# A two-layer graph network on one core: input, middle rows and denominators transposed in two 64-row halves, scores and probabilities in two buffers, and a new order of the work

## The chip, the core and the metric

The kernel runs on one core of one Trainium2 chip. TensorE (PE in the profile) multiplies matrices and transposes; each of its multiplications has a weight load of its own (PEld). VectorE (DVE), ScalarE (ACT) and GpSimd (POOL) do the rest, and SyncE (SP) issues the transfers. Each engine works through a list of its own in order and waits on semaphores. The metric is device microseconds of one launch; the kernel before took 604.53 us in the median of three runs (603.29 to 607.27).

## The reference

Thirty-two graphs of 256 nodes with 256 features pass two layers that share one adjacency matrix:

```python
h = relu(layernorm(x))
q, k, v = heads(h @ Wq.T + bq), heads(h @ Wk.T + bk), heads(h @ Wv.T + bv)   # 8 heads of 32
attn = softmax(where(adj == 0, -inf, q @ k.T / sqrt(32)))
x = x + merge(attn @ v) @ Wo.T + bo
h = relu(layernorm(x))
x = x + deg * (h @ Wi.T + b) + adj @ (h @ Wj.T)
```

Everything is fp32.

## The kernel before, in words

A graph's 256 tokens lie as two blocks of 128 partitions. The weights are split once into a high and a low fp32r part, and a product of two matrices is the sum of three passes, so that a projection (`by_feature`, `by_token`) is 12 matmuls of 128x256. The operands are split as well: ACT writes the high part while it reads the product out of PSUM, DVE the low part from the same PSUM bank.

One graph takes these steps. DVE takes the statistics of x (`statistics_1`), POOL the inverse root and the normalised rows (`rsqrt_1`, `norm_1`), PE transposes them (`turn_input`, L576) and projects queries, keys and values. PE makes the scores in two halves of four heads (`scores`, L624). For each head DVE adds the mask and takes row minima (`row_minima`, L381, scores arrive negated), ACT the exponentials with their sums (`exps`, L290), PE transposes the probabilities (`turn_probs`, L645, four calls of two heads), ACT copies them (`copy_probs`, L299) and PE weighs the values (`weigh`, L657). The inverse sums are spread over 32 columns per head, transposed by PE (`turn_denominators`, L666), copied by ACT and multiplied in by DVE (`normalise`). Then come the output projection (`project_out`), the residual (`add_input`, L494), its statistics (`statistics_2`, L398 to L408), root and normalised rows on POOL (`rsqrt_2` L238, `norm_2` L246), their transposition (`turn_hidden`, L576), the projections `neighbours` and `own`, and `aggregate` with the adjacency matrix.

A transposition on PE is a matmul with the identity. `turn` (L573) does a 128x128 block in one instruction over all 128 rows of the array; `turn_probs` does the same block in two, each over 64 of the rows (`rows_g`), which land in two PSUM banks.

The order of the work is written out by hand. Each engine has a function `step` that lists the tasks of one step and the graph each belongs to: `at(-2)` is the graph two behind the step's number. `pipeline` calls it for a few steps with numbers, then for two steps in a loop on registers, then with numbers to the end, so that in the middle one step is one graph's worth of work on every engine. All eight PSUM banks are shared out by a table (`S_ps`, `T_ps` and the line below them), and PE waits before it writes a bank until its last reader is done (`bank_read`). A task's own inputs are waited for with one semaphore each: `turn_hidden` waits for `xn2_ok`, which `norm_2` sets.

Of the kernel before, what the change touches and what calls it, by code (L numbers as in the profile page):

```python
# [12 lines left out]
P = 128  # L13
# [4 lines left out]
def graph_layers(nc, x, qk_weights, other_weights, biases, bias_rows, adjacency, ident, out):  # L18
# [13 lines left out]
    with ExitStack() as ctx:  # L32
# [31 lines left out]
        def two(name, shape, dt=F32):  # L64
# [7 lines left out]
        HT = two("HT", [P, 2, FC, N], F32R)  # L72
# [4 lines left out]
        SM = sb("SM", [P, H, TT, N])  # L77
        PR = sb("PR", [P, H, TT, N])
# [5 lines left out]
        PT = sb("PT", [P, H // 2, 2, 2 * N])  # L84
# [10 lines left out]
        MIB = two("MIB", [P, TT, D])  # L95
        OUT = two("OUT", [P, TT, D])
# [3 lines left out]
        S_ps = [banks[:, i] for i in (5, 0, 1, 4, 1, 2, 3, 0)]  # L100
        T_ps = [banks[:, 4:6:1], banks[:, 0:2:1], banks[:, 6:8:1], banks[:, 2:4:1]]
        HT_ps, Q_ps, K_ps, V_ps, R_ps, O_ps, Y_ps, GT_ps, MJ_ps, MI_ps, A_ps = (
            banks[:, i] for i in (7, 7, 3, 2, 6, 6, 5, 5, 1, 4, 2))
# [13 lines left out]
        rs2_ok, xn2_ok, x1b_ok, pe_passed, dve_mv1, dve_mv2 = (  # L117
            sem(n) for n in ("rs2_ok", "xn2_ok", "x1b_ok", "pe_passed", "dve_mv1", "dve_mv2"))
# [7 lines left out]
        AHEAD, BEHIND = 3, 4  # L126
# [9 lines left out]
        def pipeline(eng, step):  # L136
            def at_number(g):
                return lambda k: (g + k, (g + k) // 2, (g + k) % 2) if 0 <= g + k < B else None

            def at_register(i, base):  # L140
                return lambda k: (2 * i + (base + k), i + (base + k) // 2, (base + k) % 2)

            first = 8
# [23 lines left out]
        def _(sp):  # L167
# [23 lines left out]
            def store(n, half, p):  # L191
                sp.wait_ge(out_ok, n + 1)
                sp.dma_start(out_t[n], OUT[p][:]).then_inc(stored[p], N_DMA)

            def step(at):
                run(store, at(-4))
                run(load_residual, at(-2))
                run(load_x, at(+3))
# [7 lines left out]
        def _(pool):  # L206
# [3 lines left out]
            def rsqrt_1(n, half, p):  # L210
                pool.wait_ge(st1_ok, n + 1)
                pool.tensor_tensor(rs1[p][:], ve1[p][:], minus_half[:], ALU.pow).then_inc(rs1_ok, 1)  # L212
# [23 lines left out]
            def rsqrt_2(n, half, p):  # L236
                pool.wait_ge(st2_ok, n + 1)
                pool.tensor_tensor(rs2[p][:], ve2[p][:], minus_half[:], ALU.pow).then_inc(rs2_ok, 1)  # L238
# [19 lines left out]
            def step(at):  # L258
                run(rsqrt_2, at(-4))
                run(norm_2, at(-4))  # L260
                run(rsqrt_1, at(+0))
                run(add_out_bias, at(-3))
                run(norm_1, at(+0))
                run(attended_lo, at(-3))
                run(add_deg_bias, at(-3))
# [5 lines left out]
        def _(act):  # L271
# [11 lines left out]
            def exps(n, half, p, h):  # L283
                act.wait_ge(min_ok, H * n + h + 1)

                wait(act, t_mm, H // 2 * (n - 1) + h // 2 + 1)
                if h == 0:
                    wait(act, rd_ok, n - 1)
                for t in range(TT):
                    last = act.activation(PR[:, h, t], SM[:, h, t], ACT.Exp, scale=-1.0,  # L290
# [3 lines left out]
            def copy_probs(n, half, p, u):  # L294
                if u % 2 == 0:

                    wait(act, o_mm, FC * (n - 1) + u // 2 + 1)
                act.wait_ge(t_mm, H // 2 * n + u + 1)
                act.activation(PT[:, u], T_ps[u].rearrange("p g h n -> p g (h n)"), ACT.Copy).then_inc(pt_ok, 1)  # L299

            def input_hi(n, half, p):
# [3 lines left out]
                act.activation(HT[p][:, 0], HT_ps, ACT.Relu).then_inc(hthi_ok, 1)  # L305

            def q_hi(n, half, p):
# [5 lines left out]
                last.then_inc(qhi_ok, 1)  # L313

            def k_hi(n, half, p):
# [6 lines left out]
                if is_first(n):  # L322
                    other_weights_hi()

            def copy_denominators(n, half, p):
# [3 lines left out]
                act.activation(RS[:], R_ps, ACT.Copy).then_inc(r_ok, 1)  # L329
# [7 lines left out]
            def hidden_hi(n, half, p):  # L337
# [3 lines left out]
                act.activation(GT[p][:, 0], GT_ps, ACT.Relu).then_inc(gthi_ok, 1)  # L341
# [7 lines left out]
            def step(at):  # L349
                run(exps, at(-3), 5)  # L350
                run(exps, at(-3), 6)
                run(exps, at(-3), 7)
                run(k_hi, at(-2))
                run(copy_probs, at(-3), 0)
                run(copy_probs, at(-3), 1)
                run(copy_probs, at(-3), 2)
                run(copy_denominators, at(-3))
                run(copy_probs, at(-3), 3)
                run(input_hi, at(-1))
                run(hidden_hi, at(-4))  # L360
                run(exps, at(-2), 0)
                run(exps, at(-2), 1)
                run(exps, at(-2), 2)
                run(attended_hi, at(-3))
                run(exps, at(-2), 3)
                run(q_hi, at(-1))
                run(neighbours_hi, at(-4))
                run(exps, at(-2), 4)
# [5 lines left out]
        def _(dve):  # L374
            def row_minima(n, half, p, h):
                dve.wait_ge(s_mm, FC * n + h // HC + 1)

                wait(dve, exp_ok, H * (n - 1) + h + 1)
                stand_alone(dve, dve_passed)
                for t in range(TT):  # L380
                    last = dve.tensor_tensor_reduce(  # L381
                        out=SM[:, h, t], in0=S_ps[h][:, t], in1=mask[:, t], scale=1.0, scalar=3e38,
# [13 lines left out]
            def statistics(n, p, src, bn, mv, ve, bn_sem, mv_sem, ok, free=None):  # L396
# [9 lines left out]
                last.then_inc(mv_sem, 1)  # L406
                dve.wait_ge(mv_sem, n + 1)
                dve.tensor_scalar(ve[p][:], mv[p][:, :, 1], LN_EPS, None, ALU.add).then_inc(ok, 1)  # L408

            def statistics_1(n, half, p, early=False):  # L410
# [5 lines left out]
                statistics(n, p, X, bn1, mv1, ve1, dve_bn1, dve_mv1, st1_ok)  # L416
# [34 lines left out]
            def input_lo(n, half, p):  # L451
                dve.wait_ge(hthi_ok, n + 1)
                relu_lo(HT[p], HT_ps, ht_ok)

            def q_lo(n, half, p):
                dve.wait_ge(qhi_ok, n + 1)
                biased_lo(Q[p], Q_ps, bq_s, qlo_ok)

            def k_lo(n, half, p):
                dve.wait_ge(khi_ok, n + 1)  # L460
                biased_lo(K[p], K_ps, bk_s, klo_ok)
                if is_first(n):
                    other_weights_lo()
# [32 lines left out]
            def statistics_2(n, half, p):  # L496
                dve.wait_ge(x1_ok, n + 1)
                statistics(n, p, X1, bn2, mv2, ve2, dve_bn2, dve_mv2, st2_ok)

            def hidden_lo(n, half, p):  # L500
                dve.wait_ge(gthi_ok, n + 1)
                relu_lo(GT[p], GT_ps, gt_ok)
# [13 lines left out]
            def add_aggregate(n, half, p):  # L516
# [4 lines left out]
                dve.tensor_tensor(OUT[p][:], A_ps, MIB[p][:], ALU.add).then_inc(out_ok, 1)  # L521

            def step(at):
                run(denominators, at(-3))
                run(k_lo, at(-2))
                run(copy_v, at(-2))
                run(row_minima, at(-2), 0)
                run(row_minima, at(-2), 1)
                run(row_minima, at(-2), 2)
                run(input_lo, at(-1))  # L530
                run(row_minima, at(-2), 3)
                run(hidden_lo, at(-4))
                run(row_minima, at(-2), 4)
                run(normalise, at(-3))
                run(row_minima, at(-2), 5)
                run(row_minima, at(-2), 6)
                run(row_minima, at(-2), 7)
                run(statistics_1, at(+1))
                run(neighbours_lo, at(-4))
                run(q_lo, at(-1))  # L540
                run(add_own, at(-4))
                run(add_input, at(-3))
                run(statistics_2, at(-3))
                run(add_aggregate, at(-4))
# [5 lines left out]
        def _(pe):  # L550
# [8 lines left out]
            def by_feature(dst, w, src, mm):  # L559
                for c in range(FC):  # L560
                    for n, (k, u, v) in enumerate((k, u, v) for k in range(FC) for u, v in PASSES):
                        last = pe.matmul(dst[:, c], w[:, u, k, P * c:P * c + P], src[:, v, k],  # L562
# [3 lines left out]
            def by_token(dst, src, w, mm):  # L566
                for t in range(TT):
                    for n, (k, u, v) in enumerate((k, u, v) for k in range(FC) for u, v in PASSES):
                        last = pe.matmul(dst[:, t], src[:, u, k, P * t:P * t + P], w[:, v, k],  # L569
# [3 lines left out]
            def turn(dst, src, mm):  # L573
                for c in range(FC):
                    for t in range(TT):
                        last = pe.transpose(dst[:, c, P * t:P * t + P], src[:, t, P * c:P * c + P], idn[:])  # L576
                last.then_inc(mm, 1)

# [7 lines left out]
            def turn_input(n, half, p):  # L586
                pe.wait_ge(xn1_ok, n + 1)
                bank_read(n, ((pt_ok, -2, 2, 4),), ((ht_ok, -1), (qlo_ok, -1)))
                turn(HT_ps, XN[p], ht_mm)

            def project_q(n, half, p):
# [3 lines left out]
                bank_read(n, ((ht_ok, 0),), ((pt_ok, -2, 2, 4), (qlo_ok, -1)))  # L595
                by_feature(Q_ps, wq, HT[p], q_mm)

            def project_k(n, half, p):
# [3 lines left out]
                bank_read(n, ((min_ok, -1, 6, 8),), ((klo_ok, -1), (pt_ok, -2, 3, 4)))  # L602
                by_feature(K_ps, wk, HT[p], k_mm)

            def project_v(n, half, p):
# [3 lines left out]
                bank_read(n, ((out_ok, -3),), ((min_ok, -1, 5, 8), (pt_ok, -2, 3, 4), (v_ok, -1)))  # L609
                by_token(V_ps, HT[p], wv, v_mm)  # L610

            def scores(n, half, p, c):
# [3 lines left out]
                if c == 0:  # L616
                    bank_read(n, ((pt_ok, -1, 1, 4),), ((gt_ok, -3), (mib_ok, -3), (min_ok, -1, 0, 8), (min_ok, -1, 1, 8), (min_ok, -1, 2, 8), (min_ok, -1, 3, 8), (min_ok, -1, 4, 8), (min_ok, -1, 7, 8), (mj_ok, -3), (x1_ok, -2)))
                else:
                    bank_read(n, ((min_ok, 0, 2, 8), (pt_ok, -1, 3, 4)), ((klo_ok, 0), (min_ok, -1, 4, 8), (min_ok, -1, 5, 8), (min_ok, -1, 6, 8), (min_ok, -1, 7, 8), (mj_ok, -3), (out_ok, -3), (pt_ok, -1, 1, 4), (v_ok, 0)))
# [8 lines left out]
            def turn_probs(n, half, p, u):  # L628
                pe.wait_ge(exp_ok, H * n + 2 * u + 2)
                if u == 0:  # L630
                    bank_read(n, ((mib_ok, -2), (x1_ok, -1)), ((gt_ok, -2), (min_ok, 0, 0, 8), (min_ok, 0, 3, 8), (pt_ok, -1, 0, 4)))
                elif u == 1:
                    bank_read(n, ((min_ok, 0, 7, 8), (mj_ok, -2)), ((min_ok, 0, 1, 8), (min_ok, 0, 2, 8), (min_ok, 0, 4, 8), (pt_ok, -1, 1, 4)))
# [127 lines left out]
```

## Time and profile before

| | |
|---|---|
| profiled execution | 603.58 us, its span 601.3 us |
| runs | 603.29, 604.53, 607.27 us |
| PE busy | 576.8 us (96%), granted clock 0.985 over the span |
| ACT, DVE busy | 510.2 us (85%), 498.0 us (83%) |
| POOL busy | 327.6 us (54%) |
| PE on the chain that ended last | 92% of the span |

Times in rows are microseconds from the span's start. The profile records the start of every instruction; the end of a matmul is modelled, so the distance of two starts tells more of PE than a duration does. The remark in square brackets at the end of a row is the time that the engine stood idle before it and what ended that. A row with xN merges N instructions of one line.

### The profile page before, as it was taken

The page shows a single profiled execution, that of the slowest core. Times are in us where ns is not written, and L with a number is a line of the kernel's source. Part 1 is how long each engine was busy: PE and PEld are TensorE (multiplying, and loading weights), DVE is VectorE, ACT ScalarE, POOL GpSimd, SP SyncE. Part 2 cuts the span into 40 slices and gives each one's busy share as a digit, 9 for nine tenths or more (in the row PEclk, how much of TensorE's full clock was granted, in tenths as well). Part 3 has the DMA queues.
Part 4 walks back from the last instruction along what each step waited for, and adds up shares of the span by engine and source line. Part 5 has one row for each costly group of instructions (what it writes and reads, how often), then busy time and mean ns, then how long its engine had stood idle before and what let it go on. Part 6 is the DMA issues. An engine that isn't in the chain of part 4 may idle for free.

```text
span 601.3 us, 22133 instructions
## 1 busy us (share of the span) xinstructions
PE 576.8 (96%) x7600; PEld 504.6 (84%) x7600; DVE 498.0 (83%) x1871; ACT 510.2 (85%) x1447; POOL 327.6 (54%) x293
## 2 busy tenths in 40 slices
PE   7679999999999999999999999999999999999965
PEld 7658899888888988888998888898888889988854
DVE  5868888988888898888889888888988888888841
ACT  2789888998888899888889988889998888899840
POOL 5226655556656555665655566665556656553451
PEclk9889999999999999999999999999999999999996
DMA  7110111111111101111110111111011111100110
GB/s 232 45 38 19 40 53 55 34 40 56 52 39 48 52 29 40 52 52 39 49 52 26 43 52 52 36 51 52 23 47 52 54 42 50 38 18 21 38 37 35
DMA packets 28685, 28.33 MB, mean 47 GB/s; under 512 B 1760, under 2 KB 28512, under 8 KB 28640
## 3 DMA queue, kind: packets, MB, share of 16 engines
q1 hardware_dynamic: 28640, 27.73, 14.7%
q8 instruction: 28, 0.46, 0.3%
q14 instruction: 17, 0.14, 0.1%
HBM read 19.34 MB, written 8.39 MB: 46 GB/s over the span
## 4 chain that ended last, share of the span: by engine, by line
PE 92%; DVE 3%; issue 1%; ACT 1%; DMA 1%; POOL 0%; POOLq 0%; SPq 0%; DVEq 0%
PE banks L569 31%; PE banks L562 16%; PE banks L645 12%; PE banks L657 11%; PE banks L624 10%; PE banks L576 5%; PE banks L702 5%; PE banks L666 3%; DMA bias_cols<-in_biases 1%; ACT PR L290 1%; DVE bn L398 0%; DVE K L392 0%; DVE SM L381 0%; DVE X L494 0%; POOLq L32 0%
## 5 line engine op out<-in xcount | busy, mean ns | idle before, releaser
L290 ACT ACTIVATE PR<-SM,MN 128x256 f32<-128x256 f32 x512 | 253.1, 505 | 0.0
L381 DVE CUSTOM_DVE_ANT_0 SM<-banks,mask 128x256 f32<-128x256 f32 x512 | 185.5, 419 | 16.1 <-PE banks L624 15.8
L299 ACT ACTIVATE PT<-banks 128x1024 f32<-128x1024 f32 x128 | 124.2, 1026 | 13.7 <-PE banks L645 12.3
L256 POOL TENSOR_TENSOR X1B<-X,deg_bias 128x512 f32<-128x512 f32 x32 | 41.3, 1289 | 127.4 <-DVE X L494 127.4
L290 ACT ACTIVATION_READ_ACCUMULATOR PR<-SM,MN 128x1 f32 x512 | 100.9, 197 | 0.0
L233 POOL TENSOR_TENSOR OT<-OF,OT 128x512 fp32r<-128x512 f32 x32 | 41.3, 1290 | 101.7 <-ACT OT L335 101.7
L246 POOL TENSOR_SCALAR XN<-X,mv,rs 128x256 f32<-128x256 f32 x64 | 82.1, 1287 | 8.1 <-POOL rs L238 8.1
L645 PE MATMUL banks<-idn,PR 64*128 64x64 f32 x2048 | 79.7, 226 | 0.2
L645 PEld LDWEIGHTS banks<-idn,PR 64*128 64x128 f32 x2048 | 70.0, 139 | 11.1 <-issue 6.0
L220 POOL TENSOR_SCALAR XN<-X,mv,rs 128x256 f32<-128x256 f32 x64 | 77.8, 1224 | 0.7 <-POOL rs L212 0.7
L624 PEld LDWEIGHTS banks<-K,Q 32*128 32x128 f32 x1536 | 50.6, 186 | 22.2 <-issue 15.6
L657 PE MATMUL banks<-PT,V 128*32 128x256 f32 x1024 | 68.3, 385 | 0.0
L624 PE MATMUL banks<-K,Q 32*128 32x256 f32 x1536 | 63.6, 296 | 4.9 <-issue 3.0
L562 PEld LDWEIGHTS banks<-HT,w_q 128*128 128x128 f32 x384 | 47.2, 192 | 14.9 <-issue 14.8
L569 PE MATMUL banks<-w_v,HT 128*128 128x256 f32 x384 | 53.4, 287 | 2.6 <-DVE w_v L443 2.6
L562 PE MATMUL banks<-HT,w_q 128*128 128x256 f32 x384 | 53.5, 290 | 2.2 <-DVE HT L387 2.2
L329 ACT ACTIVATE RS<-banks 128x512 f32<-128x512 f32 x32 | 19.1, 598 | 40.9 <-PE banks L666 40.9
L569 PE MATMUL banks<-w_j,GT 128*128 128x256 f32 x384 | 52.2, 286 | 1.5 <-DVE GT L387 1.4
L569 PE MATMUL banks<-w_i,GT 128*128 128x256 f32 x384 | 51.9, 285 | 0.0
L569 PE MATMUL banks<-w_o,OT 128*128 128x256 f32 x384 | 50.5, 281 | 1.4 <-issue 1.4
L398 DVE BATCH_NORM_STATS2 bn<-X 128x6 f32<-128x256 f32 x128 | 48.0, 417 | 4.6 <-DMA X<-in_x 3.5
L569 PEld LDWEIGHTS banks<-w_v,HT 128*128 128x128 f32 x384 | 46.9, 188 | 4.9 <-DVE w_v L443 2.8
(64 smaller groups left out, 1013.1 us busy)
## 6 DMA issues: line engine op xcount, KB each, us to landing
X<-in_x SPq DMA_DIRECT2D x32, 256.0 KB, 2.6
XB<-in_x SPq DMA_DIRECT2D x32, 256.0 KB, 2.8
out<-OUT SPq DMA_DIRECT2D x32, 256.0 KB, 2.1
other_raw<-in_other_weights SPq DMA_DIRECT2D x1, 1024.0 KB, 7.6
qk_raw<-in_qk_weights SPq DMA_DIRECT2D x1, 512.0 KB, 3.9
adj_both<-in_adjacency SPq DMA_DIRECT2D x1, 512.0 KB, 4.8
rows<-in_bias_rows SPq DMA_DIRECT2D x1, 384.0 KB, 8.0
idn<-in_ident SPq DMA_DIRECT2D x1, 64.0 KB, 3.9
```

The costliest lines, as they stand in the source:

```text
L220: last = pool.tensor_scalar(XN[p][:, t], X[p][:, t], mv1[p][:, t, 0:1], rs1[p][:, t:t + 1], ALU.subtract, ALU.mult)
L233: pool.tensor_tensor(OT[p][:, 1], OF[p][:], OT[p][:, 0].bitcast(F32), ALU.subtract).then_inc(ot_ok, 1)
L246: last = pool.tensor_scalar(XN2[p][:, t], X1[p][:, t], mv2[p][:, t, 0:1], rs2[p][:, t:t + 1], ALU.subtract, ALU.mult)
L290: last = act.activation(PR[:, h, t], SM[:, h, t], ACT.Exp, scale=-1.0, bias=MN[p][:, h, t:t + 1], accum_out=DEN[p][:, h, t:t + 1])
L299: act.activation(PT[:, u], T_ps[u].rearrange("p g h n -> p g (h n)"), ACT.Copy).then_inc(pt_ok, 1)
L381: last = dve.tensor_tensor_reduce(out=SM[:, h, t], in0=S_ps[h][:, t], in1=mask[:, t], scale=1.0, scalar=3e38, op0=ALU.add, op1=ALU.min, ac ...
L398: last = dve.bn_stats(bn[p][:, t], src[p][:, t])
L562: last = pe.matmul(dst[:, c], w[:, u, k, P * c:P * c + P], src[:, v, k], start=(n == 0), stop=(n == FC * len(PASSES) - 1))
L569: last = pe.matmul(dst[:, t], src[:, u, k, P * t:P * t + P], w[:, v, k], start=(n == 0), stop=(n == FC * len(PASSES) - 1))
L624: last = pe.matmul(S_ps[HC * c + a][:, t], Q[p][rows_a, u, c, P * t:P * t + P], K[p][rows_a, v, c], start=(i == 0), stop=(i == len(PASSES) ...
L645: last = pe.transpose(T_ps[u][:, g, h % 2, at_col:at_col + P // 2], PR[rows_g, h, t, P * k:P * k + P], idn[rows_g, rows_g])
L657: last = pe.matmul(O_ps[HD * a:HD * a + HD, c].rearrange("p (t g i) -> p t g i", t=TT, g=2), V[p][:, k, HD * h:HD * h + HD], PT[:, h // 2] ...
```

## The change

- The transpositions of the input, of the middle rows and of the denominators are done like those of the probabilities, in two instructions of 64 rows for each block (`turn_halves`), with the result in halves of two banks. The transposed input `HT` keeps its tokens in that order (halves first); queries are written back in natural order by the matmul's output pattern, keys and values stay in the new order, and the adjacency matrix is handed over with its columns in it. `hidden_lo` becomes two DVE instructions, one per half.
- `SM` goes: DVE writes masked scores into `PR`, ACT takes exponentials in place. `PR` and `PT` get two buffers; `MIB` and `OUT` are put where the raw weights lay.
- The addition of the small constant to the variance (`ve`) moves from DVE to POOL, with a wait of POOL on itself behind it.
- All step lists and the bank table are new; a graph is spread over one more step.

```diff
-        SM = sb("SM", [P, H, TT, N])
-        PR = sb("PR", [P, H, TT, N])
+        PR = two("PR", [P, H, TT, N])
-        S_ps = [banks[:, i] for i in (5, 0, 1, 4, 1, 2, 3, 0)]
+        S_ps = [banks[:, i] for i in (4, 0, 2, 3, 6, 4, 5, 7)]
...
+        HT_ps, R_ps, GT_ps = (halves(i) for i in (2, 6, 4))
...
             def rsqrt_2(n, half, p):
                 pool.wait_ge(st2_ok, n + 1)
+                stand_alone(pool, pool_passed)
+                pool.tensor_scalar(ve2[p][:], mv2[p][:, :, 1], LN_EPS, None, ALU.add).then_inc(ve2_ok, 1)
+                pool.wait_ge(ve2_ok, n + 1)
                 pool.tensor_tensor(rs2[p][:], ve2[p][:], minus_half[:], ALU.pow).then_inc(rs2_ok, 1)
...
-            def turn(dst, src, mm):
+            def turn_halves(dst, src, mm):
                 for c in range(FC):
                     for t in range(TT):
-                        last = pe.transpose(dst[:, c, P * t:P * t + P], src[:, t, P * c:P * c + P], idn[:])
+                        for g in range(2):
+                            rows_g = slice(P // 2 * g, P // 2 * g + P // 2)
+                            last = pe.transpose(dst[:, g, P // 2 * (TT * c + t):P // 2 * (TT * c + t + 1)], src[rows_g, t, P * c:P * c + P], idn[rows_g, rows_g])
...
             def step(at):
-                run(turn_probs, at(-3), 2)
-                run(project_v, at(-2))
...
+                run(project_v, at(-3))
+                run(turn_hidden, at(-5))
+                run(turn_probs, at(-4), 2)
...
```

PE's list from one step's values to its second half of the scores. XN with a number is the middle rows, XN without one the input. Before:

```order
L569 MATMUL banks<-w_v,HT 128x256 x12
L624 MATMUL banks<-K,Q 128x256 x24
L666 MATMUL banks<-idn,RDX 128x128 x4
L645 MATMUL banks<-idn,PR 128x64 x16
L576 MATMUL banks<-idn,XN 128x128 x4
L576 MATMUL banks<-idn,XN_1 128x128 x4
L657 MATMUL banks<-PT,V 32x256 x8
L624 MATMUL banks<-K,Q 128x256 x24
```

and of the change:

```order
L588 MATMUL banks<-w_v,HT 128x256 x12
L603 MATMUL banks<-idn,XN_1 128x64 x8
L679 MATMUL banks<-idn,PR 128x64 x32
L690 MATMUL banks<-PT,V 32x256 x8
L658 MATMUL banks<-K,Q 128x256 x24
L603 MATMUL banks<-idn,RDX 128x64 x8
L690 MATMUL banks<-PT,V 32x256 x8
L658 MATMUL banks<-K,Q 128x256 x24
```

The middle rows' transposition has moved from the sixth place of the step to the second, ahead of the first half of the scores; the input's has left this stretch for the end of the step, between two calls of `turn_probs`.

DVE's list from `add_own` on. Before:

```order
L512 SCALAR_TENSOR_TENSOR MIB<-banks,deg,X1B 128x256 x2
L494 TENSOR_TENSOR X_0<-banks,XB 128x512
L398 BN_STATS bn_0<-X_0 128x6 x2
L405 BN_AGGR mv_0<-bn_0 128x2 x2
L408 TENSOR_SCALAR ve_0<-mv_0 128x2
```

and of the change (other_raw is the new place of MIB):

```order
L531 SCALAR_TENSOR_TENSOR other_raw<-banks,deg,X1B 128x256 x2
L509 TENSOR_TENSOR X_1<-banks,XB 128x512
L415 BN_STATS bn_1<-X_1 128x6 x2
L422 BN_AGGR mv_1<-bn_1 128x2 x2
L415 BN_STATS bn_1<-X 128x6 x2
```

The residual and its statistics stand behind the same neighbours as before; the small addition behind them is gone.

POOL's list where the middle rows are normalised. Before:

```order
L256 TENSOR_TENSOR X1B<-X_0,deg_bias 128x512
L238 TENSOR_TENSOR rs_0<-ve_0,minus_half 128x2
L246 TENSOR_SCALAR XN_0<-X_0,mv_0,rs_0 128x256 x2
L212 TENSOR_TENSOR rs_0<-ve_0,minus_half 128x2
L228 TENSOR_TENSOR XB<-XB,rows 128x512
```

and of the change:

```order
L254 TENSOR_SCALAR ve_0<-mv_0 128x2
L256 TENSOR_TENSOR rs_0<-ve_0,minus_half 128x2
L264 TENSOR_SCALAR XN_0<-X_0,mv_0,rs_0 128x256 x2
L225 TENSOR_SCALAR ve_0<-mv_0 128x2
L227 TENSOR_TENSOR rs_0<-ve_0,minus_half 128x2
```

The addition stands ahead of each root, and `add_deg_bias` has moved behind the root.

## Rows read from the trace of the kernel before

**Rows 1.** The page, chain of waits that ended last, share by engine.
```profile
PE 92%; DVE 3%; issue 1%; ACT 1%; DMA 1%; POOL 0%; POOLq 0%; SPq 0%; DVEq 0%
```

**Rows 2.** Busy us of PE, PEld, DVE, ACT, POOL, then granted clock, DMA, GB/s; mid-program.
```profile
300.00:412.00 112.00, 111.95 (x1505) 97.41 (x1498) 97.80 (x376) 101.29 (x293) 64.07 (x57) 1.00 0.14 44
```

**Rows 3.** Timeline of PE (start us, us, engine, line): values of two graphs.
```profile
67.03 1.68 PE L569 MATMUL banks<-w_v,HT 128*128 128x256 f32 x12
...
557.81 1.68 PE L569 MATMUL banks<-w_v,HT 128*128 128x256 f32 x12
```

**Rows 4.** Timeline of PE, one step in the middle of the program.
```profile
310.85 1.71 PE L645 MATMUL banks<-idn,PR 64*128 64x64 f32 x48
312.49 1.68 PE L569 MATMUL banks<-w_v,HT 128*128 128x256 f32 x12
314.10 0.98 PE L624 MATMUL banks<-K,Q 32*128 32x256 f32 x24
315.01 0.66 PE L666 MATMUL banks<-idn,RDX 128*128 128x128 f32 x4
315.60 0.71 PE L645 MATMUL banks<-idn,PR 64*128 64x64 f32 x16
316.24 1.09 PE L576 MATMUL banks<-idn,XN 128*128 128x128 f32 x8
317.26 1.07 PE L657 MATMUL banks<-PT,V 128*32 128x256 f32 x16
318.26 0.98 PE L624 MATMUL banks<-K,Q 32*128 32x256 f32 x24
...
328.32 1.89 PE L645 MATMUL banks<-idn,PR 64*128 64x64 f32 x46
```

**Rows 5.** Timeline of DVE in the same step.
```profile
315.37 0.42 DVE L381 CUSTOM_DVE_ANT_0 SM<-banks,mask 128x256 f32<-128x256 f32 x1 [0.47 <-PE banks L624]
...
316.06 0.42 DVE L381 CUSTOM_DVE_ANT_0 SM<-banks,mask 128x256 f32<-128x256 f32 x1
...
320.48 0.68 DVE L486 TENSOR_TENSOR OF<-banks,RS 128x512 f32<-128x512 f32 x1
321.08 0.41 DVE L381 CUSTOM_DVE_ANT_0 SM<-banks,mask 128x256 f32<-128x256 f32 x1
...
325.78 0.87 DVE L512 SCALAR_TENSOR_TENSOR MIB<-banks,deg,X1B 128x256 f32<-128x256 f32 x2
326.56 0.68 DVE L494 TENSOR_TENSOR X<-banks,XB 128x512 f32<-128x512 f32 x1
```

**Rows 6.** Timeline of all engines, the last graph's residual to its transposition.
```profile
583.17 0.69 DVE L494 TENSOR_TENSOR X<-banks,XB 128x512 f32<-128x512 f32 x1 [0.64 <-PE banks L569]
...
584.81 0.25 DVE L405 BATCH_NORM_AGGREGATE mv<-bn 128x2 f32<-128x6 f32 x2 [0.16 <-DVE bn L398]
585.09 0.17 DVE L408 TENSOR_SCALAR ve<-mv 128x2 f32<-128x2 f32 x1
...
585.34 0.71 POOL L238 TENSOR_TENSOR rs<-ve,minus_half 128x2 f32<-128x2 f32 x1
...
586.29 2.43 POOL L246 TENSOR_SCALAR XN<-X,mv,rs 128x256 f32<-128x256 f32 x2 [0.24 <-POOL rs L238]
...
588.77 0.48 PE L576 MATMUL banks<-idn,XN 128*128 128x128 f32 x1 [4.70 <-POOL XN L246]
```

**Rows 7.** Timeline of POOL, the middle rows in the step of rows 4.
```profile
312.27 2.58 POOL L246 TENSOR_SCALAR XN<-X,mv,rs 128x256 f32<-128x256 f32 x2 [0.24 <-POOL rs L238]
```

**Rows 8.** Groups of instructions on POOL, count | busy us, mean ns | idle before us.
```profile
L256 POOL TENSOR_TENSOR X1B<-X,deg_bias 128x512 f32<-128x512 f32 x32 | 41.3, 1289 | 127.4 <-DVE X L494 127.4
...
L238 POOL TENSOR_TENSOR rs<-ve,minus_half 128x2 f32<-128x2 f32 x32 | 22.8, 712 | 3.4
...
L207 POOL MEMSET minus_half<- 128x2 f32 x1 | 0.1, 99 | 0.3 <-POOLq L754 0.3
```

**Rows 9.** Timeline of POOL near the start: the longest root.
```profile
9.63 1.08 POOL L212 TENSOR_TENSOR rs<-ve,minus_half 128x2 f32<-128x2 f32 x1 [1.22 <-DVE ve L408]
```

More of the change, by code:

```diff
@@ L328, in copy_denominators @@
                 wait(act, of_ok, n)
-                act.activation(RS[:], R_ps, ACT.Copy).then_inc(r_ok, 1)
+                act.activation(by_halves(RS[:]), runs(R_ps), ACT.Copy).then_inc(r_ok, 1)
             def attended_hi(n, half, p):
@@ L340, in hidden_hi @@
                 wait(act, mi_mm, n - 1)
[L341 removed]
+                act.activation(by_halves(GT[p][:, 0]), runs(GT_ps), ACT.Relu).then_inc(gthi_ok, 1)
             def neighbours_hi(n, half, p):
@@ L497, in statistics_2 @@
                 dve.wait_ge(x1_ok, n + 1)
-                statistics(n, p, X1, bn2, mv2, ve2, dve_bn2, dve_mv2, st2_ok)
+                statistics(n, p, X1, bn2, mv2, dve_bn2, st2_ok)
             def hidden_lo(n, half, p):
                 dve.wait_ge(gthi_ok, n + 1)
-                relu_lo(GT[p], GT_ps, gt_ok)
+                hi, lo = by_halves(GT[p][:, 0]), by_halves(GT[p][:, 1])
+                for g in range(2):
+                    last = dve.scalar_tensor_tensor(out=lo[:, g], in0=runs(GT_ps)[:, g], scalar=0.0, in1=hi[:, g].bitcast(F32),
+                                                    op0=ALU.max, op1=ALU.subtract)
+                last.then_inc(gt_ok, 1)
             def neighbours_lo(n, half, p):
@@ L520, in add_aggregate @@
                 wait(dve, stored[p], N_DMA * half)
-                dve.tensor_tensor(OUT[p][:], A_ps, MIB[p][:], ALU.add).then_inc(out_ok, 1)
+                dve.tensor_tensor(OUT[p], A_ps, MIB[p], ALU.add).then_inc(out_ok, 1)
             def step(at):
-                run(denominators, at(-3))
+                run(q_lo, at(-3))
+                run(copy_v, at(-3))
+                run(denominators, at(-4))
+                run(hidden_lo, at(-5))
+                run(row_minima, at(-3), 0)
+                run(row_minima, at(-3), 1)
+                run(normalise, at(-4))
+                run(row_minima, at(-3), 2)
+                run(row_minima, at(-3), 3)
+                run(row_minima, at(-3), 4)
+                run(row_minima, at(-3), 5)
+                run(row_minima, at(-3), 6)
+                run(neighbours_lo, at(-5))
+                run(row_minima, at(-3), 7)
+                run(add_own, at(-5))
+                run(add_input, at(-4))
+                run(statistics_2, at(-4))
+                run(statistics_1, at(+0))
                 run(k_lo, at(-2))
[L526 to L529, printed above, removed]
                 run(input_lo, at(-1))
[L531 to L544, printed above, removed]
+                run(add_aggregate, at(-5))
             pipeline(dve, step)
```

230 lines of the change are left out of this document (123 added, 107 removed).

## The prediction

> **What bounds the kernel now.** I read the chain of waits first: 92% of it is PE, and nothing else reaches 4% [rows 1]. The table of busy times says what kind of bound that is: in 112 us of the middle PE is busy 111.95, at a granted clock of 1.00, its upper level of 2.4 GHz [rows 2]. PE waits for nobody there. Its timeline gives the length of a step: the values of one graph start at 67.03 and those of a graph 28 steps later at 557.81 [rows 3], so a step takes 490.78 / 28 = 17.53 us. By the same table ACT is busy 101.29 / 112 x 17.53 = 15.85 us of it, DVE 15.31 and POOL 10.03 [rows 2]. So what shortens PE's step shortens the kernel, but only until another engine's 15.85, or a loop of waits through several engines, stands in the way. Ahead of 67 us and behind 558 the pipeline fills and drains.
>
> **PE's own step.** Starts of rows give the prices. Forty-eight 64-row instructions take 310.85 to 312.49 = 1.64 us, sixteen 0.64: (1.64 - 0.64) / 32 = 31 ns each and 0.14 once for each group [rows 4]. Four 128-row ones take 0.59, eight 1.02: 108 ns each and 0.16 once [rows 4]. Now: 1.64 + 0.64 + 0.59 + 1.02 = 3.89 us a step. Changed: 64 for probabilities and 3 x 8 in place of 3 x 4, so 88 x 31.25 = 2.75 us. They stand in three groups (middle rows with two calls of the probabilities; denominators; input between the other two calls), 3 x 0.14 = 0.42. Together 3.17. PE saves **0.72 us a step**, and a step that PE alone bounds takes 17.53 - 0.72 = 16.81.
>
> **The loop that I expect to bind.** Before, the middle rows' transposition stood behind the first half of the scores, and POOL had its rows ready at 312.27 + 2.58 = 314.85, while PE came to them at 316.24 or later [rows 4, 7]. Lateness there couldn't reach the scores. Now it stands ahead of them, in second place of the step, and this closes a circle: scores, minima on DVE, the residual and its statistics behind them on DVE's list, root and normalised rows on POOL, transposition, and the next step's scores behind it on PE's list. No step can be shorter than one turn:
> - first half of the scores to DVE's first minimum: 314.10 to 315.37 = 1.27 [rows 4, 5];
> - from there to the residual, without a pause on DVE's list: eight heads' minima at 316.06 - 315.37 = 0.69, so 5.52; `normalise` 0.60; `neighbours_lo`, of the same form, 0.60; `add_own` 0.78 [rows 5]. Sum 7.50;
> - residual to transposition: in the last graph, where nothing else is in the way, 583.17 to 588.77 = 5.60 [rows 6]. POOL's two rows took 2.43 there and 2.58 in the middle [rows 6, 7]: 5.75. Of this the stretch from the statistics' end (584.81 + 0.25) to the root's start (585.34), 0.28, goes with DVE's small addition. In its place come the hand-over to POOL, 0.08 (585.26 to 585.34), the addition on POOL, e, and POOL's wait for itself, 0.24 as behind the root [rows 6]. So 5.79 + e;
> - transposition to scores: 40 x 31.25 ns + 0.14 = 1.39 and the first weighing, 317.26 to 318.26 = 1.00 [rows 4]. Sum 2.39.
>
> Together **16.95 + e**.
>
> **The unknown price e.** The trace has no addition on POOL of 128x2. Two rows of that shape bound it: a memset takes 0.10 and the root 0.71 [rows 8]. The longest root, 1.08 [rows 9], is an outer bound. An addition is nearer to the memset than to a power, but has an input to read: I take 0.20. The Trainium skill, GPSIMD Engine Reference, section 3.1, gives about 2.6 cycles an element for two inputs, from which I estimate 1.11 us of the 1.29 that such a row over 512 elements takes here [rows 8]; the rest would make e 0.18 and the sum below 0.6 us less.
>
> So a step takes 17.15 us, 0.38 less than now; PE stands idle for about 0.34 of it, ahead of the middle rows. Over 28 steps that is -10.6 us.
>
> **The rest.** DVE loses two small additions a step and gains one more instruction in `hidden_lo`; that is on DVE's list ahead of the minima, where DVE waits for the scores anyway. If that cover went, it would cost 0.2 a step. Two buffers for scores and probabilities take waits away from ACT and DVE that the trace doesn't show as bounds, so they bring nothing by themselves; without them the new order could not run. Exponentials in place, `MIB` and `OUT` in the weights' room, and the adjacency's new columns add no instruction. On SP a load of x now stands behind a residual's load, which waits for the residual of a step later; x is wanted a step after that, and the slack of some 14 us covers it. `add_deg_bias` (1.29) moves behind the root, where its reader `add_own` comes some 8 us later. Filling: the second half of the first scores follows the first half at once, no longer behind the next graph's input; I put -1.5 us. Draining: the middle rows of the last graph but one now stand ahead of the last graph's probabilities, and PE waits there for the 5.79 + e of its POOL chain with little else to do; I put +2. Neither has a row; each is held between nothing and one such chain, so +0.5 with 4 us on either side.
>
> **Sum.** -10.6 + 0.5 = -10.1 us. The profiled execution took 603.58 us with a span of 601.3; 593.5 is the same execution with the change. The median of the runs shown lies 0.95 above it, so **594 us**.
>
> **Rivals.**
> - *PE stays the bound.* The hand-overs or e are shorter than I take them, and the turn drops to PE's 16.81. For it: the turn is only 0.14 + e above. Against it: 0.08, 0.24 and 1.27 are measured. -0.72 x 28 + 0.5 = -19.7: 585 us.
> - *The addition costs as much as the root* (slower). Place: POOL, between the statistics and the root. With e = 0.71 a turn takes 17.66, +0.13 a step, +3.6 + 0.5: 609 us; with 1.08 it is 18.03, and 619. It is even with now at e = 0.58. For it: the same shape on the same engine has that row. Against it: the root is a power.
> - *ACT or DVE bound the step by waits of their own.* ACT's list leaves 17.15 - 15.85 = 1.30 for waits. The denominators' copy now comes behind the scores on PE, the attended rows' copy behind `normalise`, and the exponentials of the last two heads stand in the next step behind five copies while PE waits for them ahead of the fourth call. On DVE 15.31 and the forced 1.27 (the first head's scores use the bank that `hidden_lo` frees just ahead of them) leave 0.57. If these add up to 0.2 or 0.3 more, a step takes 17.35 to 17.5: 600 to 604 us. For it: so many turns lie close to 16.8. Against it: each of those that I added up stays under 17.1.
> - *Queries written in runs of 64 slow their matmuls* (slower). PE now writes queries to PSUM in four pieces of 64. If that doubled a projection of 1.61 us (312.49 to 314.10) [rows 4], PE's step would be 18.42 and the time 630 us; PE's saving is gone from 60 ns a matmul on. Against it: the weighing already writes such runs, 16 records of 256 in 1.00 us [rows 4]. The Trainium skill, PSUM — Partial Sum Buffer, section Specifications (TRN2), says that any non-contiguous pattern slows matmuls significantly, with lines of 8 bytes; by that rule this rival would win, and the weighing's row doesn't bear it out for runs this long.
>
> **Chances.** 0.50 for the forecast (e up to 0.4: 588 to 599 us), 0.18 for PE, 0.16 for the dear addition, 0.12 for ACT or DVE, 0.04 for the queries. A measurement of this kernel can tell about 1%, 6 us. Faster by more than that is below 598.5: nearly all of the forecast and all of PE, 0.66. Within 1%: what is left of the forecast, ACT or DVE, and half of the dear addition, 0.23. Slower: the other half and the queries, 0.11. The range reaches from PE's 585, less 1 for the filling, to the dear addition's 609: **584 to 609 us**, with about 0.17 outside.
>
> **What the profile of the changed kernel would show.** Idle PE of about 0.34 us ahead of the middle rows in every step, put down to POOL's `XN`; that row missing means PE's rival, 1 us or more the dear addition. A row of an addition on POOL of 0.1 to 0.4 us. Forty 64-row instructions in 1.4 us. PE's granted clock 1.00 in the middle. Steps of 17.15 us by the starts of the values' rows. I am wrong if PE's idle time stands at another line (a wait for ACT's exponentials ahead of the fourth call of the probabilities, or for a bank), if the projection of the queries takes more than now, or if filling and draining differ by more than 4 us.

## The result: slower, and the profile of the changed kernel

The change makes the kernel slower: 626.3 us in the median (622.66 to 627.37) against 605.43 for the kernel before on the same chip, a ratio of 1.033 with an interval of 1.029 to 1.037. 594 us were forecast, with 584 to 609 as the range. The profiled execution's span is 623.7 us, 22.4 longer than before.

The chain of waits that ended last, share by engine, where PE alone had 92% before [rows 1]:

```profile
PE 52%; DVE 22%; issue 13%; ACT 7%; POOL 5%; POOLq 1%; DVEq 0%; ACTq 0%
```

The table of busy times over the same 112 us as [rows 2], in the same columns:

```profile
300.00:412.00 112.00, 105.18 (x1540) 92.52 (x1539) 97.79 (x350) 98.36 (x281) 64.14 (x66) 1.00 0.13 42
```

PE now stands idle for 6.8 of 112 us; the granted clock is 1.00 in this stretch as before, so nothing of this is the clock's. The timeline of PE: first and last of the values' rows, two steps of the middle, and the drain.

```profile
69.51 1.57 PE L588 MATMUL banks<-w_v,HT 128*128 128x256 f32 x12
...
305.13 1.57 PE L588 MATMUL banks<-w_v,HT 128*128 128x256 f32 x12
306.86 0.47 PE L603 MATMUL banks<-idn,XN 64*128 64x64 f32 x8 [0.15 <-POOL XN L264]
307.13 1.19 PE L679 MATMUL banks<-idn,PR 64*128 64x64 f32 x32
308.25 1.07 PE L690 MATMUL banks<-PT,V 128*32 128x256 f32 x16
310.33 0.98 PE L658 MATMUL banks<-K,Q 32*128 32x256 f32 x24 [1.00 <-DVE GT L519]
311.24 0.46 PE L603 MATMUL banks<-idn,RDX 64*128 64x64 f32 x8
311.63 1.07 PE L690 MATMUL banks<-PT,V 128*32 128x256 f32 x16
...
325.28 0.46 PE L603 MATMUL banks<-idn,XN 64*128 64x64 f32 x8 [0.34 <-POOL XN L264]
...
328.56 0.98 PE L658 MATMUL banks<-K,Q 32*128 32x256 f32 x24 [0.74 <-ACT PT L316]
...
576.37 1.58 PE L588 MATMUL banks<-w_v,HT 128*128 128x256 f32 x12
...
595.53 0.47 PE L603 MATMUL banks<-idn,XN 64*128 64x64 f32 x8 [3.08 <-POOL XN L264]
```

The 28 steps between the rows that answer to [rows 3] take 576.37 - 69.51 = 506.86, 18.10 us each in place of 17.53: +16.1. Up to the first of them 2.5 us are lost (69.51 against 67.03), behind the last 3.8 (623.7 - 576.37 = 47.3 against 43.5). Together 22.4. These are two single executions, and the spans of one kernel's runs differ by some 5 us (620.8 to 625.5 for the changed one), so 2.5 and 3.8 are rough.

In the step, a short idle time ahead of the middle rows (L603) is there as forecast. The long one is new: ahead of the first half of the scores (L658). The timeline of all engines around it:

```profile
307.37 0.60 ACT L358 ACTIVATE GT<-banks 128x512 fp32r<-128x512 f32 x1
...
307.50 0.24 DVE L488 RECIPROCAL RD<-DEN 128x16 f32<-128x16 f32 x1
307.69 1.28 POOL L274 TENSOR_TENSOR X1B<-X,deg_bias 128x512 f32<-128x512 f32 x1
307.77 1.54 DVE L493 COPY RDX<-RD 128x256 f32<-128x256 f32 x2
...
307.86 1.94 ACT L316 ACTIVATE PT<-banks 128x1024 f32<-128x1024 f32 x2
...
309.24 0.74 DVE L519 SCALAR_TENSOR_TENSOR GT<-banks,GT 128x256 fp32r<-128x256 f32 x2
...
311.61 0.42 DVE L398 CUSTOM_DVE_ANT_0 PR<-banks,mask 128x256 f32<-128x256 f32 x1 [1.63 <-PE banks L658]
...
327.47 0.74 DVE L519 SCALAR_TENSOR_TENSOR GT<-banks,GT 128x256 fp32r<-128x256 f32 x2
```

Two copies spread the denominators (`RDX`, L493). They take 1.54 us here, and they end just after POOL's addition `X1B` (`add_deg_bias`), which began 0.08 ahead of them. Behind them on DVE's list stands `hidden_lo` (`GT`, L519), and the scores write the bank that it frees: they start 0.35 after its end. In the next step the releaser reads `ACT PT`, but that step's `GT` ends at 327.47 + 0.74 = 328.21, and the scores start 0.35 later again, at 328.56; `scores` waits for the first of ACT's two copies only, which is done about 1 us earlier. So it is DVE in both. The view of the copies' line, of the kernel after (count, then least, median and most ns of one):

```profile
L493 DVE COPY RDX<-RD x64: 279/290/1400, 36.7 to 594.8; 128x256 f32<-128x256 f32 x64
```

The median is the old price: one copy of a pair is held, the other not. 26 of the 32 pairs take more than 1.2 us. The same view of the kernel before:

```profile
L478 DVE COPY RDX<-RD x64: 283/293/311, 31.8 to 572.9; 128x256 f32<-128x256 f32 x64
```

There POOL's addition came right behind the residual [rows 8], when no copy ran.

### The profile page after: what moved, and what is told of

It is laid out like the page before. It is cut to its first block, busy times and chain, and to the rows that moved or that the text cites. A ratio compares the mean times of both kernels' runs of the same rounds, so it can differ in the third digit from the quotient of the medians.

```text
span 623.7 us, 22894 instructions
## 1 busy us (share of the span) xinstructions
PE 566.6 (91%) x7984; PEld 496.6 (80%) x7984; DVE 512.5 (82%) x1839; ACT 516.4 (83%) x1447; POOL 343.5 (55%) x357
## 4 chain that ended last, share of the span: by engine, by line
PE 52%; DVE 22%; issue 13%; ACT 7%; POOL 5%; POOLq 1%; DVEq 0%; ACTq 0%
PE banks L588 16%; PE banks L581 9%; PE banks L658 8%; DVE PR L398 7%; PE banks L690 6%; PE banks L679 5%; PE banks L603 4%; ACT PT L316 3%; ACT PR L307 3%; POOL XN L264 2%; PE banks L734 2%; DVE RDX L493 2%; DVE Q L409 2%; DVE GT L519 2%; POOL rs L256 2%
## 5 line engine op out<-in xcount | busy, mean ns | idle before, releaser
L307 ACT ACTIVATE PR<-PR,MN 128x256 f32<-128x256 f32 x512 | 253.9, 505 | 6.3 <-DVE MN L398 4.6
L398 DVE CUSTOM_DVE_ANT_0 PR<-banks,mask 128x256 f32<-128x256 f32 x512 | 183.3, 420 | 52.0 <-PE banks L658 52.0
L316 ACT ACTIVATE PT<-banks 128x1024 f32<-128x1024 f32 x128 | 128.0, 1027 | 0.6
L307 ACT ACTIVATION_READ_ACCUMULATOR PR<-PR,MN 128x1 f32 x512 | 100.6, 196 | 0.0
L658 PEld LDWEIGHTS banks<-K,Q 32*128 32x128 f32 x1536 | 51.3, 188 | 51.2 <-ACT PT L316 27.1
L679 PE MATMUL banks<-idn,PR 64*128 64x64 f32 x2048 | 83.7, 225 | 4.9 <-issue 2.6
L658 PE MATMUL banks<-K,Q 32*128 32x256 f32 x1536 | 64.2, 298 | 23.2 <-DVE GT L519 13.9
L679 PEld LDWEIGHTS banks<-idn,PR 64*128 64x128 f32 x2048 | 73.0, 138 | 9.7 <-issue 5.4
L254 POOL TENSOR_SCALAR ve<-mv 128x2 f32<-128x2 f32 x32 | 7.3, 228 | 132.3 <-DVE mv L422 132.3
L588 PE MATMUL banks<-w_j,GT 128*128 128x256 f32 x384 | 55.3, 294 | 1.5 <-DVE GT L519 1.5
L588 PEld LDWEIGHTS banks<-w_j,GT 128*128 128x128 f32 x384 | 48.6, 192 | 6.1 <-DVE GT L519 1.7
L581 PE MATMUL banks<-HT,w_k 128*128 128x256 f32 x384 | 50.6, 281 | 1.5 <-DVE HT L404 1.5
```

What stands on the lines that cost most here:

```text
L307: last = act.activation(PR[p][:, h, t], PR[p][:, h, t], ACT.Exp, scale=-1.0, bias=MN[p][:, h, t:t + 1], accum_out=DEN[p][:, h, t:t + 1])
L316: act.activation(PT[p][:, u], T_ps[u].rearrange("p g h n -> p g (h n)"), ACT.Copy).then_inc(pt_ok, 1)
L398: last = dve.tensor_tensor_reduce(out=PR[p][:, h, t], in0=S_ps[h][:, t], in1=mask[:, t], scale=1.0, scalar=3e38, op0=ALU.add, op1=ALU.min, ...
L581: last = pe.matmul(dst[c], w[:, u, k, P * c:P * c + P], src[:, v, :, k].rearrange("p g t i -> p g (t i)"), start=(n == 0), stop=(n == FC * ...
L588: last = pe.matmul(dst[:, t], block(u, k, t), w[:, v, k], start=(n == 0), stop=(n == FC * len(PASSES) - 1))
L658: last = pe.matmul(S_ps[HC * c + a][:, t], Q[p][rows_a, u, c, P * t:P * t + P], K[p][rows_a, v, c], start=(i == 0), stop=(i == len(PASSES) ...
```

## The experiments

The explanation to be tested: the addition on POOL holds up a copy that comes to run beside it; in the new order this happens in nearly every step, and the loop of waits through the scores hands it on. Against it: the new place of the denominators on DVE's list would cost this anyway, or DVE as a whole is slowed while POOL adds. Each ratio below is to the kernel before on the same chip.

**The addition put elsewhere** (POOL's list of the changed kernel):

```diff
                 run(rsqrt_1, at(-1))
-                run(add_deg_bias, at(-5))
                 run(norm_1, at(-1))
+                run(add_deg_bias, at(-5))
```

> The changed kernel with one line of POOL's list moved: add_deg_bias behind norm_1 in place of ahead of it. Theory A (the denominators' copy on DVE, 1.5 us in place of 0.5, is held up by POOL's two-input addition X1B that runs at the same moment, and this delays hidden_lo and with it the first half of the scores): the copy falls back to about 0.5 us, a step to 17.2 us, the kernel to about 598 us. Theory B (the copy is slow for its place beside ACT's and PE's work, or beside any work of POOL): the copy stays at 1.4 us or more, the kernel at 620 to 627 us. Theory C (the copy is slow, but the excess comes from POOL's chain ahead of the middle rows): the copy falls and the step stays at 18 us or more.

Measured: 603.0 us, ratio to before 0.994 (0.990 to 0.998). Timeline of DVE and POOL:

```profile
314.45 0.51 DVE L493 COPY RDX<-RD 128x256 f32<-128x256 f32 x2
...
314.65 2.55 POOL L235 TENSOR_SCALAR XN<-X,mv,rs 128x256 f32<-128x256 f32 x2 [0.29 <-POOL rs L227]
...
317.17 1.28 POOL L274 TENSOR_TENSOR X1B<-X,deg_bias 128x512 f32<-128x512 f32 x1
```

One line of one list gives back 23 us. The copy takes 0.51 again, with POOL's normalised rows starting beside it and the addition 2.2 us behind. The steps are 17.30 us (69.73 to 554.09 in 28), 0.1 over the expected; that the time is 603 and not 598 lies in this and in the start and the end, which stay longer than before.

**The other instruction moved** (DVE's list; the addition stays):

```diff
-                run(denominators, at(-4))
                 run(hidden_lo, at(-5))
+                run(denominators, at(-4))
```

> The changed kernel with hidden_lo ahead of the denominators on DVE's list. Theory A: the copy may still meet X1B and take 1.0 to 1.5 us, but it now fills DVE's wait for the scores (1.6 us) and the scores no longer stand behind it: a step 17.2 to 17.4 us, 597 to 605 us. If the path through hidden_lo to the scores isn't what sets the step (theory C), the step stays at 18 us or more.

Measured: 602.7 us, 0.995 (0.992 to 0.998). Timeline of all engines:

```profile
311.38 0.46 PE L603 MATMUL banks<-idn,XN 64*128 64x64 f32 x8 [0.34 <-POOL XN L264]
...
312.02 1.28 POOL L274 TENSOR_TENSOR X1B<-X,deg_bias 128x512 f32<-128x512 f32 x1
...
312.51 0.76 DVE L519 SCALAR_TENSOR_TENSOR GT<-banks,GT 128x256 fp32r<-128x256 f32 x2 [0.60 <-ACT GT L358]
...
313.55 0.64 DVE L493 COPY RDX<-RD 128x256 f32<-128x256 f32 x2
...
313.86 0.98 PE L658 MATMUL banks<-K,Q 32*128 32x256 f32 x24
```

`hidden_lo` runs beside the addition and takes 0.76, against 0.74 before; the scores follow without a pause. But the copies hardly meet the addition any more, which the expectation had left open: here they start 0.25 behind its end, nowhere more than 0.04 ahead of it, and no pair takes more than 0.76. So this run takes away the meeting and the place ahead of the scores at once and doesn't part the two; the reduction below leaves the place and takes only the hold away. What is left is the loop that the forecast described, with 0.34 of idle time ahead of the middle rows and a step of 17.28 (67.76 to 551.67 in 28).

**The same meeting made in the kernel before** (POOL's list; L256 is moved ahead of the normalised rows):

```diff
                 run(rsqrt_2, at(-4))
+                run(add_deg_bias, at(-4))
                 run(norm_2, at(-4))
...
-                run(add_deg_bias, at(-3))
```

> The kernel before with one line of POOL's list moved: add_deg_bias between the middle rows' root and their normalisation, where it starts as DVE's copy of the denominators starts. Theory A: the copy, 0.49 us for its two instructions before, takes 1.4 us or more in nearly every step; PE is still the bound, since DVE had 0.9 and 0.5 us of idle time behind it, so the time stays within 1% of the kernel before. Theory B (the copy's length comes with the changed kernel's other work): the copy stays at 0.5 us.

Measured: 618.5 us, 1.019 (1.012 to 1.026); steps of 17.91 (68.93 to 570.40 in 28). Timeline:

```profile
301.41 1.28 POOL L256 TENSOR_TENSOR X1B<-X,deg_bias 128x512 f32<-128x512 f32 x1
...
301.56 1.47 DVE L478 COPY RDX<-RD 128x256 f32<-128x256 f32 x2
```

The copy slows in the old kernel just the same, in 30 of 32 pairs to 1.29 us or more, so it is the meeting and not the new order. That time would stay was a miss: 1.0 us more on DVE costs 0.38 a step there too. The same edit lets the normalised rows wait 1.28 us for the addition, so how much of the 0.38 is the copy's stays open.

**Another instruction in the copy's place.** Two wide reciprocals were to do the work of the small one and its copies.

```diff
-                dve.reciprocal(RD[p][:], DEN[p][:]).then_inc(dve_rd, 1)
...
-                    last = dve.tensor_copy(RDX[p][:, t], RD[p][:, :, t:t + 1].to_broadcast([P, H, HD]))
+                    last = dve.reciprocal(RDX[p][:, t], DEN[p][:, :, t:t + 1].to_broadcast([P, H, HD]))
```

> The changed kernel with the reciprocal taken once per column straight into the spread denominators: two reciprocals of 128x256 take the place of the small reciprocal, DVE's wait for it and the two copies. Theory A in its stricter form (only the copy, and not DVE as such, is held up by X1B): the two reciprocals take about 0.8 us in all though X1B still runs beside them, a step about 17.2 us, the kernel about 598 us. If anything that DVE does at that moment is held up (theory B), the reciprocals take 1.5 us or more and the time stays at 620 us or above.

Measured: 718.1 us, 1.181 (1.172 to 1.190). A miss, and its time tells nothing of the dispute, by the group of that line (count, busy us, mean ns):

```profile
L491 DVE RECIPROCAL RDX<-DEN 128x256 f32<-128x256 f32 x64 | 107.4, 1719 | 2.0 <-ACT PR L307 2.0
```

A reciprocal over 256 columns takes 1.72 us by itself. The durations do tell something: every pair takes 3.35 to 3.37 us, whether the addition ran beside it (31 pairs) or not (one), so this instruction isn't held either. Next, a reduction over one element, which writes the same values, takes the copy's place:

```diff
-                    last = dve.tensor_copy(RDX[p][:, t], RD[p][:, :, t:t + 1].to_broadcast([P, H, HD]))
+                    last = dve.tensor_reduce(RDX[p][:, t], RD[p][:, :, t:t + 1].to_broadcast([P, H, HD]).rearrange("p h (d o) -> p h d o", o=1), AX_X, ALU.max)
```

> The changed kernel as it is, with the denominators spread by a reduction over one element (the same values, the same places, two instructions of 128x256) in place of a copy; X1B still runs beside it. Strict theory A (the copy as such is held up by X1B, other DVE instructions are not): the two take 0.7 to 0.9 us, a step 17.3 to 17.5, the kernel 602 to 607 us. If any DVE instruction there is held up, they take 1.5 us or more and the time stays above 620.

Measured: 605.4 us, 1.001 (1.000 to 1.002). Timeline:

```profile
315.40 1.28 POOL L274 TENSOR_TENSOR X1B<-X,deg_bias 128x512 f32<-128x512 f32 x1
...
315.52 0.74 DVE L493 TENSOR_REDUCE RDX<-RD 128x256 f32<-128x256 f32 x2
```

Lists and meeting are those of the changed kernel (30 of the 32 pairs run beside the addition), and the reductions take their 0.74 throughout. So the copy's form is held up, not DVE; and since POOL's list is untouched, what the first test gained did not come from its earlier normalised rows. The reduction is dearer alone (0.74 against 0.49) and still saves 21 us.

**What the rest of the forecast missed.** Filling: the changed kernel splits the other weights behind the first queries on ACT and DVE; here (on top of the moved `hidden_lo`) behind the first keys.

```diff
             def q_lo(n, half, p):
...
-                if is_first(n):
-                    other_weights_lo()
...
             def k_lo(n, half, p):
...
+                if is_first(n):
+                    other_weights_lo()
```

> The kernel with hidden_lo first (e3), and the four other weights split behind the first graph's keys again, as in the kernel before, in place of behind its queries. If the later split is what delays the start, the first graph's values start near 17.5 us in place of 19.8 (17.7 before) and the kernel takes about 2.3 us less, 600 us; the steps stay at 17.3. If the start is set by the order of the first steps as such, nothing changes, 602 to 603 us.

Measured: 598.9 us, 0.992 (0.989 to 0.994). The first values on PE's timeline, before this edit (with `hidden_lo` moved) and with it:

```profile
19.77 2.93 PE L588 MATMUL banks<-w_v,HT 128*128 128x256 f32 x12 [2.50 <-DVE w_v L458]
```

```profile
16.31 1.68 PE L588 MATMUL banks<-w_v,HT 128*128 128x256 f32 x12 [0.34 <-DVE w_v L458]
```

The wait for the split weights falls from 2.50 to 0.34 us; the values of the fourth graph start 1.8 earlier (65.96 against 67.76). Single executions differ here, but the two groups don't overlap: 67.76 to 70.12 in the profiled kernels with the late split (the one with wide reciprocals, whose steps are longer, left out), 65.96 to 67.09 in the three with the early one.

**The small addition back on DVE** (also on top of the moved `hidden_lo`):

```diff
-                pool.tensor_scalar(ve2[p][:], mv2[p][:, :, 1], LN_EPS, None, ALU.add).then_inc(ve2_ok, 1)
-                pool.wait_ge(ve2_ok, n + 1)
...
+                dve.tensor_scalar(ve[p][:], mv[p][:, :, 1], LN_EPS, None, ALU.add).then_inc(ok, 1)
```

> The kernel with hidden_lo first (e3), and the addition to the variance back on DVE. The prediction's loop (scores, minima, residual, POOL, middle rows, scores) is to lose 0.23 us, from 17.31 to about 17.08, close to PE's own 17.05 busy us a step: about 6 us less, 597 us, and PE's wait for POOL's rows ahead of the middle rows shrinks below 0.1. If that loop doesn't bind, the steps stay at 17.3 or grow with DVE's list, 602 us or more.

Measured: 596.7 us, 0.986 (0.983 to 0.989); steps of 17.14 (70.12 to 550.15 in 28). Waits of PE for the middle rows (us, times, longest), first with the addition on POOL, then on DVE:

```profile
PE banks L603 <- POOL XN L264: 13.8, 22, 5.0
```

```profile
PE banks L599 <- POOL XN L258: 7.6, 2, 4.8
```

Only the two waits of the drain are left. This opens the forecast's loop, and PE is the bound again.

**All three together:**

> hidden_lo first, the weights split behind the keys and the addition on DVE, together. If the three costs add up: steps of 17.1 us, the start 2.3 us earlier, 594 to 596 us, 1.5 to 1.8% under the kernel before. If DVE's longer list takes the addition's gain back: 600 us.

Measured: 596.2 us, 0.987 (0.985 to 0.989): the median doesn't tell it from the last one. The profiled span is 4.1 shorter (592.0 against 596.1), but that shows no gain: it belongs to the fastest of six runs, the other to the slowest of four, whose granted clock was 0.83 from 20 to 50 us against 1.00 here. What the earlier split adds on top of the last edit stays open.

**Draining.** On top of that, in the last graph's step alone its last probabilities, their copies and its denominators go ahead of the middle rows of graph 30, on PE, ACT and DVE (PE's list shown):

```diff
-                run(turn_hidden, at(-5))
+                if not is_tail(at(-4)):
+                    run(turn_hidden, at(-5))
                 run(turn_probs, at(-4), 2)
                 run(turn_probs, at(-4), 3)
                 run(weigh, at(-4), 0)
+                if is_tail(at(-4)):
+                    run(turn_hidden, at(-5))
```

> The combined version with one change more, in the draining steps alone: in the step of the last graph's last probabilities, the third and fourth call of its transpositions, their copies, the first weighing and the denominators stand ahead of the transposition of the last but one graph's middle rows and of its two readers, on PE, ACT and DVE. The steps in the loop are untouched (17.16 us). Theory D (the forecast kernel's drain is long since PE waits there for POOL's rows of graph 30 with graph 31's probabilities ready behind the wait): in the combined version PE idles 2.87 us from 562.2 to 565.08 for those rows while ACT finishes the last exponentials at 563.7. With the order turned round the last probabilities start at about 562.8, the last projection of the attended rows at about 569.9 in place of 572.65, and the span falls by 2 to 3 us: 593.5 to 594.5 us against the 596.2 of the combined version, ratio to the kernel before 0.982 to 0.984. Rival (the drain is bound by the last graph's own chain through its exponentials and the residual, and the wait for POOL's rows is covered by it): the last residual does not move by more than 0.5 us and the time stays at 596 us, ratio 0.987.

Measured: 592.5 us (590.6 to 594.3), 0.9785 (0.9756 to 0.9813): faster than both kernels. From the last values (547.15) to the end of the span (590.2) it is 43.05, against 45.55 without the edit (546.45 to 592.0): 2.5 us, as expected. 2.0 of it are there when the last `w_o` starts (24.23 behind the values against 26.20); the other 0.5 comes behind it, where the granted clock was 0.68 against 0.50 over 582 to 587 us. The table of busy times and the timeline of PE in this version:

```profile
300.00:412.00 112.00, 111.92 (x1596) 98.87 (x1595) 101.11 (x385) 104.77 (x298) 64.98 (x59) 1.00 0.16 49
```

```profile
308.78 0.46 PE L608 MATMUL banks<-idn,XN 64*128 64x64 f32 x8
...
310.25 1.07 PE L695 MATMUL banks<-PT,V 128*32 128x256 f32 x16
311.26 0.98 PE L663 MATMUL banks<-K,Q 32*128 32x256 f32 x24
...
314.48 1.69 PE L593 MATMUL banks<-w_j,GT 128*128 128x256 f32 x12
316.04 1.69 PE L593 MATMUL banks<-w_i,GT 128*128 128x256 f32 x12
317.56 1.54 PE L593 MATMUL banks<-w_o,OT 128*128 128x256 f32 x12
318.94 1.58 PE L586 MATMUL banks<-HT,w_k 128*128 128x256 f32 x12
320.45 0.71 PE L684 MATMUL banks<-idn,PR 64*128 64x64 f32 x16
...
321.83 1.64 PE L586 MATMUL banks<-HT,w_q 128*128 128x256 f32 x12
```

PE is busy 111.92 of 112 us, and the span is 11.1 us shorter than that of the kernel before.

## Why the prediction was wrong

**The step that failed** is one sentence of "The rest": "`add_deg_bias` (1.29) moves behind the root, where its reader `add_own` comes some 8 us later." It asked who waits for the result, and not what runs beside the instruction. The lists shown ahead of the prediction hold `X1B`'s new place; that DVE's copies fall on that moment had to be worked out from the two timelines. What it put at nothing was 1.0 us more for nearly every pair of copies (1.54 for 0.49), 0.95 us a step (18.10 for 17.15), and 23 us of the kernel by the test that moved the addition away. With it fell the cover claimed for `hidden_lo`, "where DVE waits for the scores anyway": once `hidden_lo` is late, the scores wait for DVE.

**The loop** was right piece by piece, within 0.2 us, but for one piece. Measured in the step from 310.33 to 328.56: scores to first minimum 1.28 (1.27 forecast); minima to residual 7.50 (311.61 to 319.11; 7.50); residual to transposition 6.17 (to 325.28; 5.79 + 0.20 = 5.99); transposition to scores 3.28, where 2.39 stood. Sum 18.23, the step's length. The last piece was taken as PE's own work alone; a second branch runs beside it, through ACT's and DVE's halves of `GT`, and with the held-up copies ahead of it that branch is the longer. In the last version the piece is 308.78 to 311.26 = 2.48. Of the forecast's 17.15 the tests gave 17.28 with `hidden_lo` moved, where this loop binds.

**The unknown price** came out as taken: the addition on POOL is 0.228 us in the mean (0.20 forecast), and PE's short waits in the steps, 0.11 to 0.38, stand at `XN`. The dear addition and the queries' runs of 64 (1.52 against 1.46 us a projection) are out. The rival of "ACT or DVE by waits of their own" had the right engine and the wrong wait and size: DVE's slack of 0.57 was counted with the copies at their old price.

**PE's own step** was mis-sized. The turning groups came out near the 3.17 forecast: 1.39 and 0.39 in the changed kernel (306.86 to 308.25, 311.24 to 311.63), and in the last version 1.47 for the first (308.78 to 310.25) and 1.38 for the third (320.45 to 321.83), 3.16 to 3.24 together. What they replace was priced low, if anything: the forty-eight read at 1.64 take 1.88 in the next step (328.32 to 330.20). But with PE as the bound a step takes 17.14 to 17.15 and not 16.81. These rows of the kernel before (timeline of PE, the same four projections) are to be laid beside those of the last version:

```profile
321.64 1.58 PE L569 MATMUL banks<-w_j,GT 128*128 128x256 f32 x12
323.06 1.58 PE L569 MATMUL banks<-w_i,GT 128*128 128x256 f32 x12
324.49 1.58 PE L569 MATMUL banks<-w_o,OT 128*128 128x256 f32 x12
325.90 1.54 PE L562 MATMUL banks<-HT,w_k 128*128 128x256 f32 x12
327.28 1.10 PE L702 MATMUL banks<-MJ,adjT_r 128*128 128x256 f32 x8
```

From start to start they took 1.42, 1.43, 1.41 and 1.38; in the last version 1.56, 1.52, 1.38 and 1.51, together 0.33 more. `w_j` now stands behind the 32-row scores and `w_k` ahead of 64-row transpositions, where before `w_j` came behind `w_q` and `w_k` ahead of `aggregate`, all over 128 rows. I counted what a change of shape costs the group that was moved, and not its new neighbours. That reading was not tested, and why `w_i` is late stays open. So the forecast's 17.15 was met in the end for another reason: by PE's step, not by the loop.

**Filling and draining** were +0.5 in the forecast and are 2.5 + 3.8 = +6.3. In the filling the split of the weights behind the queries was overlooked; splitting them behind the keys brings it back. In the draining the mechanism was the one named (PE waits for POOL ahead of the last probabilities, 3.08 us at 595.53), with 2 forecast and 3.8 measured. In the combined version, without the held-up copies and with the addition on DVE, it is 45.55 - 43.5 = 2.1, the size forecast; the last experiment took 2.5 away.

The sum, span against span: the steps +16.1 for -10.6, filling +2.5 for -1.5, draining +3.8 for +2.

## What to carry to other kernels

For an instruction that moves, ask not only who waits for its result but what will run beside it on the other engines, VectorE beside GpSimd above all, and lay the two timelines over one another. A loop of waits has branches: price each from the fork to where they meet, with the durations they have in their new company. Before giving up a reordering that lost, look for the one instruction whose duration changed: here moving one line of one list turned +3.3% into -0.6%, and another such move with three edits more turned it into -2.1%.

## What the runs showed of the hardware

A two-input addition of 128x512 on POOL held DVE's copy (128x256, each element read 32 times, SBUF to SBUF) until its own end: 1.47 and 1.54 us in place of 0.49 for a pair. Once in the changed kernel the pair began first; then it took its 0.49, and the addition took 1.44 in place of 1.28 (timeline of DVE and POOL):

```profile
544.40 0.49 DVE L493 COPY RDX<-RD 128x256 f32<-128x256 f32 x2
...
544.60 1.44 POOL L274 TENSOR_TENSOR X1B<-X,deg_bias 128x512 f32<-128x512 f32 x1
```

Beside POOL's normalised rows, an instruction with one tensor, the pair took 0.49 to 0.82. Beside the addition a pair of reductions (0.74) and `hidden_lo`, which reads PSUM (0.76), went on as ever. The Trainium skill, Advanced Engine Details and Errata, section VectorE Performance Modes, says that VectorE's second SBUF port is shared with GpSimd, that GpSimd's instructions and VectorE's two-port ones block each other, and lists copies among those that have a two-port mode and reductions among those that don't. The runs agree: the copy was held, and the reduction wasn't. Whether this copy ran in a two-port mode no row shows. How long it is held depends here on POOL's instruction.

A reciprocal on DVE grows with its columns: 244 ns for 128x16 in the small form and 1719 ns for 128x256, some 6 ns for each further column.
